# Exponents of quantised rows through a PSUM bank, scaling factors in PSUM

## The diff under test

The AND writes a PSUM bank, `ps_u` for the first sequence and `ps_x` for the others, instead of `mb`, and L892 reads it there. The factors that L886 multiplies with are written to columns of the other `ps_x` bank. Since all units share one bank, each AND waits for the L892 before it, and three waits of TensorE keep matmuls off these banks until all units of a sequence are done.

```diff
+        ctx_factors = ps_x[:, 1, NG:2 * NG]
+        x_factors = ps_x[:, 1, 2 * NG:3 * NG]
...
                 if f == 0:
                     pe.wait_ge(had2_done, 1)
+                    pe.wait_ge(v_done, NQ)
...
                 n = main_number(b, i, kb)
+                if g == (0 if b else 1):
+
+                    pe.wait_ge(v_done, (b + 1) * NQ)
                 if n >= 2:
                     pe.wait_ge(g_used, n - 1)
...
-            def inverse_scales(peak, eps, safe, inverse, scales):
+            def inverse_scales(peak, eps, safe, inverse, scales, factors):
...
-                nc.vector.tensor_scalar(inverse, inverse, FP8_MAX, None, ALU.mult).then_inc(dve_step, 1)
+                nc.vector.tensor_scalar(factors, inverse, FP8_MAX, None, ALU.mult).then_inc(dve_step, 1)
...
-                nc.vector.tensor_scalar(mb[:, k, :].bitcast(I32), v.bitcast(I32), EXPONENT, None,
+
+                exponents = (ps_x if b else ps_u)[:, 0, :]
+                if n:
+                    dve.wait_ge(v_done, n)
+                nc.vector.tensor_scalar(exponents.bitcast(I32), v.bitcast(I32), EXPONENT, None,
                                         ALU.bitwise_and).then_inc(dve_step, 1)
                 dve.wait_ge(dve_step, step.next())
-                nc.vector.tensor_scalar(mb[:, k, :], mb[:, k, :], LEAST_NORMAL, ROUNDER, ALU.max,
+                nc.vector.tensor_scalar(mb[:, k, :], exponents, LEAST_NORMAL, ROUNDER, ALU.max,
                                         ALU.mult).then_inc(v_done, 1)
...
-                quantise(b, i, cols(ctx_sb, i * D, D), cols(cmax, i * KC, KC), zb[:, i % 2, :], (ctx_read, 1))
+                quantise(b, i, cols(ctx_sb, i * D, D), cols(ctx_factors, i * KC, KC), zb[:, i % 2, :], (ctx_read, 1))
...
-                quantise(b, TI + i, v, cols(xinv, i * KC, KC), v, (dve_step, 1))
+                quantise(b, TI + i, v, cols(x_factors, i * KC, KC), v, (dve_step, 1))
```

More of the change, by code:

```diff
@@ L879, in context_scales @@
                 dve.wait_ge(cmax_done, b)
-                inverse_scales(cmax[:], W_EPS, camax[:], cmax[:], sw[:])
+                inverse_scales(cmax[:], W_EPS, camax[:], cmax[:], sw[:], ctx_factors)
             def quantise(b, u, src, inverse, v, read):
@@ L923, in x_scales @@
                 a, m = i0 * KC, n * KC
-                inverse_scales(cols(xamax, a, m), ACT_EPS, cols(xsafe, a, m), cols(xinv, a, m), cols(sx, a, m))
+                inverse_scales(cols(xamax, a, m), ACT_EPS, cols(xsafe, a, m), cols(xinv, a, m), cols(sx, a, m),
+                               cols(x_factors, a, m))
             def x_unit(b, i):
                 v = first_zn[i] if b == 0 else zb[:, i % 2, :]
-                quantise(b, TI + i, v, cols(xinv, i * KC, KC), v, (dve_step, 1))
+                quantise(b, TI + i, v, cols(x_factors, i * KC, KC), v, (dve_step, 1))
             def block_scales():
@@ L1087, in _ @@
             dve.wait_ge(spread_turned, 1)
-            inverse_scales(ps_x[:, 1, 0:NG], W_EPS, camax[:], cmax[:], sw[:])
+            inverse_scales(ps_x[:, 1, 0:NG], W_EPS, camax[:], cmax[:], sw[:], ctx_factors)
             context_unit(0, 0)
```

## The program it belongs to

```python
x = x + _L0_xattn_ref(_layernorm(x, axis=-1), ctx_2048)
x = x + _L0_ffn_ref(_layernorm(x, axis=-1), L0_ffn_W1, L0_ffn_W2, L0_ffn_W3)

def _L0_xattn_ref(x, weight):
    xq = quant_dequant_act_1x128(x)            # one factor for each row and 128 columns
    wq = quant_dequant_weight_128x128(weight)  # one factor for each 128 x 128 block
    return jnp.einsum('emk,enk->emn', xq, wq)
# both: safe = max(amax, eps); q = (xb * (448 / safe)).astype(float8_e4m3fn); q * (safe / 448)

def _L0_ffn_ref(x, W1, W2, W3):
    hidden = jax.nn.silu(x @ W1.T) * (x @ W3.T)
    return fwht(hidden) @ W2.T
```

## Baseline

| what | value |
|---|---|
| median of the runs | 602.47 us |
| the profiled execution, its own time | 599.12 us |
| its span in the profile | 597.3 us |
| busy of the span: TensorE, VectorE, ScalarE, GpSimd | 560.9, 350.0, 210.4, 117.6 us |
| 12.0 to 46.5 us (start): TensorE, VectorE | 27.21, 31.37 us of 34.5 |
| 75.4 to 135.6 us (first gate phase): TensorE, VectorE | 57.33, 51.66 us of 60.2 |
| 160 to 200 us (first down phase): TensorE, VectorE | 36.48, 36.05 us of 40 |
| 200 to 300 us: TensorE, VectorE | 100.00, 67.66 us of 100 |
| the AND of sequence 1's last unit starts | 177.70 us |

### Profiler output for the unedited kernel

The page is one execution under the profiler, slowest core; times in us unless marked ns, Lnnn a source line. Parts: engine busy times, 40 slices in busy tenths (PEclk is TensorE's granted clock), DMA queues, the critical chain, the costliest instruction groups (busy, mean ns, idle before and its releaser), DMA issues.

```text
span 597.3 us, 7107 instructions
## 1 busy us (share of the span) xinstructions
PE 560.9 (94%) x2530; PEld 253.6 (42%) x2530; DVE 350.0 (59%) x815; ACT 210.4 (35%) x389; POOL 117.6 (20%) x105
## 2 busy tenths in 40 slices
PE   2876899989999999999999999999999999999997
PEld 1432344433434444444444444444444444444443
DVE  6987689878788748776663167876751122222101
ACT  1766877897553211332221022332130122222000
POOL 1763513311106015430000034510000000000000
PEclk9898999998999999999999999999999999999999
DMA  8999967999201421210013031000022000000000
GB/s 283 289 205 312 328 141 169 213 236 232 60 1 34 100 89 35 66 41 2 0 20 86 19 99 26 19 18 2 0 50 74 19 0 2 1 0 1 18 19 35
DMA packets 87763, 49.91 MB, mean 84 GB/s; under 512 B 65712, under 2 KB 74160, under 8 KB 87472
## 3 DMA queue, kind: packets, MB, share of 16 engines
q1 hardware_dynamic: 79328, 44.22, 29.0%
q10 hardware_dynamic: 8400, 5.24, 3.3%
HBM read 25.33 MB, written 8.39 MB: 56 GB/s over the span
## 4 chain that ended last, share of the span: by engine, by line
PE 78%; DVE 6%; ACT 5%; DMA 5%; issue 2%; SPq 2%; POOL 0%; ACTq 0%; DVEq 0%
PE ps_d L507 24%; PE ps_g L456 24%; PE ps_u L456 23%; PE ps_g L396 2%; DVE wn L1006 2%; PE ps_x L436 2%; DMA h_lo<-w_mixed_dram 1%; PE ps_d L388 1%; DMA ring<-in_L_ffn_W_dram 1%; DMA w<-in_L_ffn_W_dram 1%; DMA w<-wn 1%; PE ps_u L406 1%; ACT wn L620 1%; DVE x_sb L947 1%; SPq L294 1%
## 5 line engine op out<-in xcount | busy, mean ns | idle before, releaser
L456 PE MATMUL ps_g<-zt,w 128*128 128x512 f16 x768 | 177.9, 382 | 4.4 <-DMA w<-wn 2.8
L456 PE MATMUL ps_u<-zt,w 128*128 128x512 f16 x768 | 176.2, 379 | 0.0
L507 PE MATMUL ps_d<-w2s,h_hi 128*128 128x512 f16 x512 | 152.2, 379 | 3.5 <-issue 1.8
L456 PEld LDWEIGHTS ps_g<-zt,w 128*128 128x128 f16 x768 | 75.4, 98 | 97.3 <-DMA w<-wn 3.8
L456 PEld LDWEIGHTS ps_u<-zt,w 128*128 128x128 f16 x768 | 75.0, 98 | 90.8 <-DVE ps_d L1019 0.8
L507 PE MATMUL ps_d<-w2s,h_lo 128*128 128x512 f16 x256 | 97.0, 379 | 0.0
L1019 DVE SCALAR_TENSOR_TENSOR ps_d<-hid,hid_sc,ps_u 128x512 f32<-128x512 f32 x64 | 48.1, 752 | 73.5 <-PE ps_u L456 60.0
L686 ACT CAST h_hi<-ps_d 128x512 f16<-128x512 f32 x64 | 37.4, 584 | 151.7 <-DVE ps_d L1019 151.7
L679 ACT ACTIVATE hid<-ps_g,silu_sc 128x512 f32<-128x512 f32 x64 | 43.7, 683 | 97.9 <-PE ps_g L456 97.9
L507 PEld LDWEIGHTS ps_d<-w2s,h_hi 128*128 128x128 f16 x512 | 49.5, 98 | 65.2 <-issue 5.3
L786 POOL TENSOR_TENSOR zb<-zb,mb 128x512 f32<-128x512 f32 x28 | 37.4, 1336 | 151.2 <-DVE mb L892 143.6
(11 more groups left out here) (106 smaller groups left out, 393.4 us busy)
## 6 DMA issues: line engine op xcount, KB each, us to landing
ring<-in_L_ffn_W_dram SPq DMA_DIRECT2D x32, 256.0 KB, 3.5
ctx_sb<-in_ctx_dram SPq DMA_DIRECT2D x16, 256.0 KB, 4.1
x_sb<-in_x_dram SPq DMA_DIRECT2D x16, 256.0 KB, 3.8
w<-in_L_ffn_W_dram SPq DMA_DIRECT2D x16, 256.0 KB, 6.8
out_dram<-x_sb SPq DMA_DIRECT2D x16, 256.0 KB, 2.0
w_mixed_dram<-h_hi ACTq DMA_DIRECT2D x2, 1024.0 KB, 5.9
w_mixed_dram<-w2s ACTq DMA_DIRECT2D x2, 1024.0 KB, 11.5
w<-w_mixed_dram SPq DMA_DIRECT2D x2, 1024.0 KB, 8.4
```

What stands on the lines that cost most here:

```text
L456: last = nc.tensor.matmul(bank, w13[:, w, wt, j * P:(j + 1) * P], zt[:, z, :], start=n == 0, stop=n == 3 * KC - 1)
L507: last = nc.tensor.matmul(ps_d[:, i % 2, :], ht[:, at:at + P], cols(w2s_f16, (2 * c + s) * D, D), start=n == 0, stop=n == 3 * HC - 1)
```

## Measured

New time over old: 1.0072, so slower.

With the change the kernel takes 605.11 us (median of 6 runs, 604.15 to 606.33), and 601.87 us without it (median of 6 runs, among them the three whose median is 602.47 us). The ratio is 1.0072, with a 95% interval of 1.0045 to 1.0099: slower by about 4.3 us, 2.7 to 6.0 us by the interval; the two medians by themselves lie 3.2 us apart.

A forecast was written before the change was run, and what follows sets the result against it. TensorE was taken as full from about 200 us, so only the first third, with VectorE on the chain, could move. The terms made plus 1.5 to 3.5 us together; forecast 604.6 us, range 601.8 to 606.8.

The forecast's parts named there:

- The length of the steps: VectorE's two exponent steps in a unit: 0.65 to 0.69 us each with one PSUM side, against 0.43 us undisturbed.
- The 1.38 us cases: Exponent steps on VectorE holding waits of 0.95 us beside a running GpSimd operation; expected to go, earning nothing.
- Those freed stalls: Some 8 us of VectorE stalls at the start, off the chain of waits; taking them away was to earn nothing.
- the rival: At the start, freed stalls let GpSimd finish rounding about 4 us earlier, reaching later products: 598.5 us; chance of faster 0.13.
- The gate phase: First gate phase: three units on the chain to a late transpose, plus 1.5 us at most, 1.0 to 1.5 likely.
- the unit after them: The unit following those three on VectorE, busy 36 of 40 us there: 0.5 us more.
- The guard wait ahead of the first product of sequence 1: TensorE waits in the down phase for the last unit's last step: about 1.2 us, part swallowed by later VectorE waits.
- Nothing after gives it back: After the first product of sequence 1, no later part of the kernel recovers the predicted plus 1.5 to 3.5 us.

## Looking back

### Why the prediction was right, and where it was off

The forecast was 604.6 us, slower, 2.1 us over the 602.47 us of before; 605.11 us was measured, and a change of 4.3 us (2.7 to 6.0), about twice as much. The main cause is the one it named. VectorE's two exponent steps take 0.69 us each once one side is a PSUM bank, and 0.43 us from SBUF to SBUF. In the eight units of sequence 1 that is 0.53 us a unit, in a stretch where VectorE, ScalarE, the weights' transposes and TensorE follow each other with little slack. With only sequence 1's units sent through PSUM the kernel took 1.0054 times as long (1.0034 to 1.0074), with only sequence 0's 0.9999 (0.9978 to 1.0021). With no PSUM at all, but the AND done twice in seven units, it took 1.0049 (1.0026 to 1.0071), where about 1 us may come of a lower mean clock (0.9850 instead of 0.9873). So VectorE's time is what counts in the main, whatever spends it.

Point by point:

- The length of the steps was estimated at 0.65 to 0.69 us, from an operation of the same size with a PSUM operand that took 0.69 us. They measured 0.691 and 0.695 us: the size was right, on thin grounds. The operation that it was taken from has two tensor inputs, and the multiplication of a unit took the same 0.69 us with both inputs in SBUF, so that row did not tell a PSUM side from a second tensor.
- The 1.38 us cases, in which a step waited beside a running GpSimd operation, were expected to go: the longest step now takes 0.696 us, and GpSimd's first rounding operation fell from at most 1.66 us to at most 1.28 us. The Trainium skill, "GPSIMD Engine Reference", section "1. Specifications", names contention of the two engines at SBUF when VectorE runs a two-port mode or has two SBUF inputs; the traces agree, as all three operations of a unit now have one PSUM side and none is held up.
- Those freed stalls were expected to earn nothing, since the start hangs on W2's transposes and its way through DRAM. GpSimd did finish its rounding 3.3 us earlier (38.8 instead of 42.1 us), and the fold of W2 still began when its DMA landed, at 46.67 us instead of 46.52 us. With only sequence 0 changed no time was gained: right, and the rival, a kernel of 598.5 us by the freed stalls, did not come.
- The gate phase was mis-sized. The prediction counted three units in the chain that ends in the late transpose of a weight, "plus 1.5 us at most", and 0.5 us for the unit after them, 2.0 us up to the down phase; the profile shows 3.42 us (93.11 instead of 89.69 us). The two other profiles with the same seven units in PSUM show 2.66 us (only sequence 1 changed) and 2.22 us (the last unit left in SBUF), so the term was 0.2 to 1.4 us short. It priced only the units that stood in the chain of waits before. But in every profile the down phase begins 12.9 to 13.3 us after VectorE has made the row peaks of the weights, and seven units stand ahead of these in VectorE's list: 3.7 us at 0.53 us each, of which 3.40 us arrived there. With longer steps the chain went through six units up to the down phase, and a second weight transpose came late (1.09 us of new wait).
- The guard wait ahead of the first product of sequence 1 (TensorE now waits there until the last unit has left the bank) was put at about 1.2 us, "of which later waits for VectorE swallow part". It measured 1.45 us, and nothing was swallowed: from this product to the next wait for VectorE the time is 17.47 us with and without the wait. By itself, added to the old kernel, the wait measured 0.93 us in the profile and 1.0002 (0.9982 to 1.0022) in the runs, so it is the smaller part.
- "Nothing after gives it back" held: 402.08 us to the end before, 402.14 us after.

The two mis-sized terms make the middle of the profile 5.0 us longer (4.3 us in the profile with only sequence 1 changed), against 1.5 to 3.5 us in the sum; the runs moved by 4.3 us (2.7 to 6.0). That the forecast time lies within 0.5 us of the measured one is in part luck: it was set against 602.47 us, the median of three runs before, and all six have 601.87 us.

Left open is the start of the profile after, in which the first gate phase begins 2.1 us later (77.55 instead of 75.44 us). In the 4 us from 60 us on TensorE ran for the most part at the lower of its two clock levels (1.2 instead of 2.4 GHz). It had stood idle for 4.4 us instead of 2.3 us ahead of W2's fold, but the idle time alone does not tell: with only the factors in PSUM the granted clock of these 4 us was 0.62 after an idle time of 2.6 us, with only sequence 1 changed 1.00 after 3.4 us. The rows of these 4 us (TensorE, its weight loads, VectorE, ScalarE, GpSimd; granted clock, DMA share, GB/s), before:

```profile
60.00:64.00 4.00, 4.00 (x14) 1.54 (x13) 3.90 (x16) 2.85 (x5) 3.91 (x4) 1.00 1.02 358
```

and after, with the granted clock at 0.57:

```profile
60.00:64.00 4.00, 3.76 (x7) 1.69 (x8) 3.93 (x16) 1.30 (x2) 2.88 (x3) 0.57 1.01 377
```

Three of the four profiles with the changed start show such a late begin (77.04 to 78.08 us), and the fourth, with only sequence 0 changed, has 74.71 us; the four with the old start have 75.44 to 75.84 us. The runs show no loss for it: 0.9999 with only sequence 0 changed, 0.9997 with only the factors in PSUM. Their mean granted clocks over 12 executions each, 0.9870 and 0.9871, are those of the kernel before (0.9868 and 0.9873), so by these numbers neither part makes the lower level more frequent. The six executions with the whole change have 0.9845; whether the change as a whole lowers the clock, and what of the 4.3 us that would be, was not settled.

### What to carry to other kernels

Before a tile is moved to PSUM, look at what its operations cost from SBUF to SBUF when nothing disturbs them: here the move took away stalls of 0.95 us where nobody waited for them and added 0.26 us to each step where the chain ran. The chain of waits shows one path, and where it names no releaser the code tells which semaphore ended the wait; so a change that lengthens many equal steps must be priced on all of them that lie in a stretch with little slack, not only on those that stand in the chain now. A guard that a shared buffer needs belongs to its price: here it made TensorE wait for a unit whose data it did not yet use.

### What the runs showed of the hardware that was not expected

- A PSUM bank on one side only, written or read, costs VectorE the same: 695 ns when the AND writes it and 691 ns when the next step reads it, against 427 ns for SBUF to SBUF, for 128 x 512 values of four bytes.
- Reading the broadcast factors (128 x 4 of a unit) from PSUM made the multiplication neither slower nor faster where it was undisturbed (0.69 us), but took away its stalls beside GpSimd (1.69 and 1.77 us at the start before, at most 0.69 us after, also with only the factors in PSUM).
- After a wait of 2.87 us ahead of the down phase TensorE went on at full clock in one profile (the whole change, 1.00 in the next 3 us) and at 0.51 in another (the whole change, with the last unit of sequence 1 left in SBUF), and after 2.95 us at 1.00 with only sequence 1 changed and at 0.50 with the AND done twice. The length of the wait alone did not decide. The lower level (1.2 instead of 2.4 GHz) cost about 0.7 us on the way to the next product (13.34 instead of 12.62 us).
